# Projection of 12500 items in 24 blocks of 512 columns and one of 212, in place of 25 of 500, with the split mix kept in the weights' buffer

## The chip, the cores and the metric

One Trainium2 chip, all eight of its cores. Each core computes 128 of the 1024 rows of the batch with the same program and shares nothing with the others but the memory. The metric is the device time, in microseconds (us), of the slowest core in one execution.

## What is computed

```python
mask = (sequence_ids != 0)[..., None]
gathered = item_embeddings[jnp.clip(sequence_ids - 1, 0)]      # 1024 x 200 x 512
pooled = jnp.where(mask, gathered, 0.0).sum(axis=1) / jnp.maximum(mask.sum(axis=1), 1)
user_rep = pooled @ W_rec.T + b_rec
retrieved = item_embeddings[retrieved_indices].mean(axis=1)    # 50 per row
gate = jax.nn.sigmoid(jnp.concatenate([user_rep, retrieved], 1) @ gate_W.T + gate_b)
fused = gate * user_rep + (1.0 - gate) * retrieved
logits = fused @ proj_W.T + proj_b                             # 1024 x 12500
```

All is float32. There are 12500 items, the hidden size is 512.

## The kernel before

**Counts and the embedding stage.** Nothing is gathered. From the ids the kernel first builds, for each of its 128 rows, the counts of all items (`make_tables`, L629), and then multiplies these counts by the whole embedding table. The table comes in 49 units of 128x1024 (two tiles of 128 items by 512), `raw<-emb`. ScalarE (ACT) rounds each unit to float32r, `high` (`split_high`, L342); VectorE (DVE) subtracts, `low` (`split_low`, L531); TensorE (PE) multiplies both by the counts, which ACT and DVE write to `weight` (`retr_weight` L334, `hist_weight` L525): 8 matmuls of 512 columns for one unit (`sum_unit`, L643), 392 in all.

**The small stage.** Pooled rows are turned, multiplied by `W_rec` (L700) and by the gate's weights (L711, L717), 32 matmuls of 128 columns each; DVE forms the mix, `fused` above, and splits it into `mix_high` and `mix_low` (L606 to L609), buffers of their own.

**The projection.** `proj_W` comes in 50 units of 128x1000, two to a block of 500 items: unit one has the weights of the hidden quarters k = 0 and 1, unit two those of k = 2 and 3. The same splits by ACT and DVE write `high` and `low`, a ring of four slots (`PARTS`). For each quarter k PE issues three matmuls into the block's PSUM bank (L736 to L738): mix_high by high, mix_high by low, mix_low by high. So a block is 12 matmuls of 500 columns. The last of the 25 blocks is cut into two halves of 250 columns in two banks, each with 12 matmuls of 250, so that the first half can be taken out and stored while PE works on the second (`pieces`, `take_half`).

The bias is split into three bf16 parts, goes through a DRAM buffer (`store_bias`, `load_bias`, L348 and L355), and is added by a matmul of three rows, `ones` by `bias_row` (`add_bias`, L658), for four blocks at a time; these four use different rows of the array. ACT takes finished blocks out of PSUM into `stage` (`take_logits`, L364) and issues a store for every two blocks on its own DMA queue (L382), and for each half of the last (L376).

**What sets the order.** The order on each engine is that of the code. ACT issues, for block n, the two splits of block n + 2, between them the store of the pair before, and then the take of block n. A split waits for `unit_used`, that is until PE has released the slot four units before. DVE's split follows ACT's. PE waits for `low_ready` before each quarter k. The loads are issued by SP, in the order of `load_order`, into 16 slots of `raw` and 8 of `raw_extra`; a load waits until the slot's last content was split.

The buffers of the later stages lie where those of the counts were (`EARLY`); `SPARE` is padding, so that `wgate_sb`, which is loaded early, lies behind them.

Of the kernel before, what the change touches and what calls it, by code (L numbers as in the profile page):

```python
# [49 lines left out]
NCOL = 500  # L50
NBLK = ITEMS // NCOL
# [5 lines left out]
BIAS_COLS = -(-NBLK // QUARTERS) * NCOL  # L57
# [17 lines left out]

STORES = [sum(i % STAGE == s for i in list(range(NBLK // 2)) + 2 * [NBLK // 2]) for s in range(STAGE)]
assert ROWS == P and TILE_IDS <= P and HI % 2 == 0 and BIAS_P * BIAS_N == ITEMS and TAIL < PARTS
# [5 lines left out]
SPARE = EARLY - 4 * (EXTRA * 2 * HID + STAGE * 2 * NCOL + 2 * HID + 7 * KT * ROWS)  # L83
# [47 lines left out]
def build(nc, ids, emb, w_rec, b_rec, w_gate, b_gate, w_proj, b_proj, out):  # L131
    bias_dram = nc.dram_tensor("bias_dram", (3, ITEMS), BF16, kind="Internal").ap()
    with ExitStack() as ctx:
# [44 lines left out]
        with ExitStack() as later:  # L178
# [9 lines left out]
            mix_high = sb("mix_high", [P, KT, ROWS], F32R, later)  # L188
            mix_low = sb("mix_low", [P, KT, ROWS], F32R, later)
# [4 lines left out]


# [15 lines left out]
        def width(u):  # L211
            return 2 * HID if u < E_UNITS else 2 * NCOL
# [53 lines left out]
        half_done = sem("half_done")  # L266
# [41 lines left out]
        def _(act):  # L308
# [42 lines left out]
            def load_bias():  # L351
                act.wait_ge(bias_stored, 16)
                for r in range(QUARTERS):
                    blocks = bias_dram.rearrange("j (n c) -> j n c", c=NCOL)[:, r::QUARTERS, :]
                    act.dma_start(bias_row[QUARTER * r:QUARTER * r + 3, 0:blocks.shape[1] * NCOL], blocks)\  # L355
                        .then_inc(bias_loaded, 16)

            def take_logits(n):
# [5 lines left out]
                nc.scalar.activation(stage[:, s, half * NCOL:(half + 1) * NCOL], logits[n % 8],  # L364
                                     ACT.Copy).then_inc(block_taken, 1)

            def take_half(half):

                n, s = NBLK - 1, NBLK // 2 % STAGE
                act.wait_ge(half_done, half + 1)  # L370
                if half == 0:
                    act.wait_ge(stored[s], 16 * (n // 2 // STAGE))
                bank, cols = pieces(n)[half]
                nc.scalar.activation(stage[:, s, cols], logits[bank][:, cols], ACT.Copy).then_inc(block_taken, 1)
                act.wait_ge(block_taken, NBLK + half)
                act.dma_start(out[:, n * NCOL + cols.start:n * NCOL + cols.stop], stage[:, s, cols])\  # L376
                    .then_inc(stored[s], 16)

            def store(first, blocks):
                s = first // 2 % STAGE  # L380
                act.wait_ge(block_taken, first + blocks)
                act.dma_start(out[:, first * NCOL:(first + blocks) * NCOL],  # L382
                              stage[:, s, 0:blocks * NCOL]).then_inc(stored[s], 16)
# [231 lines left out]
        def _(pe):  # L615
# [33 lines left out]
            def add_bias(first):  # L649

                for n in range(first, min(first + QUARTERS, NBLK)):
                    if n >= len(logits):

                        pe.wait_ge(block_taken, n - len(logits) + len(pieces(n)))
                    rows = slice(QUARTER * (n % QUARTERS), QUARTER * (n % QUARTERS) + 3)
                    col = n // QUARTERS * NCOL
                    for bank, cols in pieces(n):
                        nc.tensor.matmul(logits[bank][:, cols], ones[rows, :],  # L658
# [125 lines left out]
```

## Time and profile before

| what | value |
|---|---|
| median of 3 runs | 212.09 us (211.92 to 212.38) |
| the profiled execution's own time | 212.28 us |
| its span on the slowest core (core 3), first to last instruction | 210.5 us |
| spans of the eight cores | 209.2 to 210.5 us |
| PE busy | 191.5 us (91%) |
| DVE busy | 164.0 us (78%) |
| ACT busy | 157.8 us (75%) |
| DMA, mean over the span | 292 GB/s |

The own time is 1.8 us more than the span: what lies before the first and after the last instruction. Busy times of PE overlap, since a matmul's record reaches from its start to its drained end; so the price of a matmul in a dense stretch is read from the distance of the starts, not from the mean duration. A row's name is output<-inputs; two numbers such as 128x500 are partitions and elements.

### The profile page before, as it was taken

The page shows a single profiled execution, that of the slowest core. Times are in us where ns is not written, and L with a number is a line of the kernel's source. Part 1 is how long each engine was busy: PE and PEld are TensorE (multiplying, and loading weights), DVE is VectorE, ACT ScalarE, POOL GpSimd, SP SyncE. Part 2 cuts the span into 40 slices and gives each one's busy share as a digit, 9 for nine tenths or more (in the row PEclk, how much of TensorE's full clock was granted, in tenths as well). Part 3 has the DMA queues.
Part 4 walks back from the last instruction along what each step waited for, and adds up shares of the span by engine and source line. Part 5 has one row for each costly group of instructions (what it writes and reads, how often), then busy time and mean ns, then how long its engine had stood idle before and what let it go on. Part 6 is the DMA issues. An engine that isn't in the chain of part 4 may idle for free.

```text
span 210.5 us, 2987 instructions; the slowest of 8 cores (209.2 to 210.5 us)
## 1 busy us (share of the span) xinstructions
PE 191.5 (91%) x1097; PEld 158.5 (75%) x1097; DVE 164.0 (78%) x231; ACT 157.8 (75%) x217; POOL 1.4 (1%) x9
## 2 busy tenths in 40 slices
PE   0275798999999999999999999999999999999994
PEld 0274685878888888888888879978878787878784
DVE  4999994987798877777777734678878888887860
ACT  2689989877777777777777636268888888888861
POOL 2000000000000000000000000000000000000000
PEclk9999769999999999999999999999999999999999
DMA  3999999999999999999999999948999999993223
GB/s 90 321 340 311 343 321 311 346 341 331 315 307 337 317 291 299 313 336 327 316 321 321 332 339 327 324 151 225 338 347 313 335 325 312 296 340 160 97 100 146
DMA packets 17604, 61.38 MB, mean 292 GB/s; under 512 B 2666, under 2 KB 3125, under 8 KB 17333
## 3 DMA queue, kind: packets, MB, share of 16 engines
q1 hardware_dynamic: 15106, 54.63, 80.7%
q10 hardware_dynamic: 2483, 6.55, 7.9%
q8 instruction: 9, 0.15, 0.2%
q14 instruction: 6, 0.05, 0.1%
HBM read 54.70 MB, written 6.47 MB: 291 GB/s over the span
## 4 chain that ended last, share of the span: by engine, by line
PE 84%; DVE 11%; ACT 2%; issue 1%; DMA 1%; DVEq 0%; ACTq 0%
PE psum L643 40%; PE psum L736 11%; PE psum L738 11%; PE psum L737 11%; PE psum L629 4%; DVE lo_word L502 3%; DVE hi_word L492 3%; DVE lo_word L518 2%; PE psum L717 2%; PE psum L711 2%; PE psum L700 2%; DMA raw_ids<-ids 1%; PE psum L658 1%; DVE hi_word L511 1%; ACT high L342 1%
## 5 line engine op out<-in xcount | busy, mean ns | idle before, releaser
L342 ACT ACTIVATE high<-raw 128x1024 fp32r<-128x1024 f32 (+1 forms) x81 | 85.2, 1052 | 25.1 <-PE psum L643 19.1
L531 DVE TENSOR_TENSOR low<-raw,high 128x1024 fp32r<-128x1024 f32 (+1 forms) x81 | 98.1, 1211 | 7.1 <-ACT high L342 5.8
L643 PE MATMUL psum<-high,weight 128*128 128x512 f32 x196 | 76.6, 391 | 0.3 <-DVE low L531 0.3
L643 PE MATMUL psum<-low,weight 128*128 128x512 f32 x196 | 76.3, 389 | 0.0
L643 PEld LDWEIGHTS psum<-high,weight 128*128 128x128 f32 x196 | 36.8, 188 | 8.7 <-DVE low L531 0.8
L643 PEld LDWEIGHTS psum<-low,weight 128*128 128x128 f32 x196 | 36.8, 188 | 7.5
L736 PE MATMUL psum<-high,mix_high 128*128 128x500 f32 (+1 forms) x104 | 40.3, 387 | 0.0
L738 PE MATMUL psum<-high,mix_low 128*128 128x500 f32 (+1 forms) x104 | 39.6, 381 | 0.0
L737 PE MATMUL psum<-low,mix_high 128*128 128x500 f32 (+1 forms) x104 | 39.5, 379 | 0.0
L629 PE MATMUL psum<-hi_word,lo_word 125*128 125x98 fp8e5 x256 | 17.1, 239 | 15.6 <-DVE lo_word L518 14.5
L629 PEld LDWEIGHTS psum<-hi_word,lo_word 125*128 125x128 fp8e5 x256 | 15.9, 116 | 16.6 <-issue 10.7
L525 DVE CAST weight<-counts 128x256 fp32r<-128x256 uint8 x49 | 14.3, 292 | 17.3 <-ACT high L342 15.0
L531 DVE TENSOR_TENSOR low<-raw_extra,high 128x1000 fp32r<-128x1000 f32 x18 | 21.5, 1200 | 5.5 <-ACT high L342 5.1
L736 PEld LDWEIGHTS psum<-high,mix_high 128*128 128x128 f32 x104 | 19.5, 188 | 5.2 <-issue 1.3
L342 ACT ACTIVATE high<-raw_extra 128x1000 fp32r<-128x1000 f32 x18 | 18.6, 1039 | 5.7 <-PE psum L738 4.4
L738 PEld LDWEIGHTS psum<-high,mix_low 128*128 128x128 f32 x104 | 19.5, 188 | 3.7
L737 PEld LDWEIGHTS psum<-low,mix_high 128*128 128x128 f32 x104 | 19.6, 188 | 3.5
L334 ACT ACTIVATE weight<-counts 128x256 fp32r<-128x256 uint8 x49 | 19.6, 401 | 0.0
L319 ACT ACTIVATE counts<-psum 128x784 uint16<-128x784 f32 (+1 forms) x17 | 12.9, 784 | 3.1 <-PE psum L629 3.1
L364 ACT ACTIVATE stage<-psum 128x500 f32<-128x500 f32 x24 | 13.7, 570 | 1.1 <-PE psum L738 1.1
L328 ACT ACTIVATE hi_word<-hi_word,word_shift,word_factor 128x980 uint16<-128x980 uint16 (+2 forms) x10 | 10.2, 1025 | 1.2 <-DVE hi_word L492 1.2
L502 DVE TENSOR_TENSOR lo_word<-lo_ramp,lo_runs 128x2048 uint16<-128x2048 uint16 (+2 forms) x10 | 10.1, 1006 | 0.0
(66 smaller groups left out, 69.7 us busy)
## 6 DMA issues: line engine op xcount, KB each, us to landing
raw<-emb SPq DMA_DIRECT2D x49, 512.0 KB, 14.1
raw<-w_proj SPq DMA_DIRECT2D x32, 500.0 KB, 17.2
raw_extra<-w_proj SPq DMA_DIRECT2D x18, 500.0 KB, 14.1
logits<-stage ACTq DMA_DIRECT2D x12, 500.0 KB, 7.9
wgate_sb<-w_gate SPq DMA_DIRECT2D x1, 2048.0 KB, 19.3
wrec_sb<-w_rec SPq DMA_DIRECT2D x1, 1024.0 KB, 18.7
logits<-stage ACTq DMA_DIRECT2D x2, 125.0 KB, 2.3
raw_ids<-ids SPq DMA_DIRECT2D x1, 128.0 KB, 2.6
```

The lines of the kernel that those rows point to most:

```text
L319: nc.scalar.activation(counts[:, :, first:stop], table[:, i % TABLE_SLOTS, 0:stop - first, 0:HI].rearrange("p b h -> p h b"), ACT.Copy).th ...
L334: nc.scalar.activation(weight[:, u % PARTS, :, 1, :], count_bytes[:, 2 * u:2 * u + 2, 1, :], ACT.Copy).then_inc(retr_weight_ready, 1)
L342: nc.scalar.activation(high[:, u % PARTS, 0:width(u)], raw_of(u)[:, 0:width(u)], ACT.Copy).then_inc(high_ready, 1)
L364: nc.scalar.activation(stage[:, s, half * NCOL:(half + 1) * NCOL], logits[n % 8], ACT.Copy).then_inc(block_taken, 1)
L502: nc.vector.tensor_tensor(lo_word[:, g % ONEHOTS, 0:cols.stop - cols.start, :].rearrange("p c (a b) -> p c a b", b=DUP), lo_ramp[:, :].rea ...
L525: nc.vector.tensor_copy(weight[:, u % PARTS, :, 0, :], count_bytes[:, 2 * u:2 * u + 2, 0, :])\
L531: nc.vector.tensor_tensor(low[:, u % PARTS, 0:width(u)], raw_of(u)[:, 0:width(u)], high[:, u % PARTS, 0:width(u)].bitcast(F32), ALU.subtract)\
L629: last = nc.tensor.matmul(table[:, i % TABLE_SLOTS, j, 0:HI], lo_bytes[0:TILE_IDS, g % ONEHOTS, half * SIDE + r, :], hi_bytes[0:TILE_IDS, ...
L643: last = nc.tensor.matmul(to, weight[:, u % PARTS, t, which, :], part[:, u % PARTS, t * HID:(t + 1) * HID], start=tile == 0 and part is hi ...
L736: nc.tensor.matmul(to, mix_high[:, k, :], w_high, start=False, stop=False)
L737: nc.tensor.matmul(to, mix_high[:, k, :], w_low, start=False, stop=False)
L738: last = nc.tensor.matmul(to, mix_low[:, k, :], w_high, start=False, stop=k == KT - 1)
```

## The change

The block width `NCOL` goes from 500 to 512, one whole PSUM bank in float32. There are still 25 blocks, of which the last has 212 columns (`LAST_COLS`) and is no longer cut into halves: it takes 12 matmuls of 212 in place of 24 of 250. A unit of `proj_W` has 1024 elements to a partition, the last two have 424; in DRAM each unit has rows of 1024. All offsets within a unit, `t * cols`, follow. The bias rows are loaded by five DMAs in place of four. The last three blocks are stored one by one. `mix_high` and `mix_low` lose their own buffers and become views of slots 0 and 1 of `weight`, whose last use as the counts' weights lies before the small stage.

```diff
-NCOL = 500
-NBLK = ITEMS // NCOL
+NCOL = 512
+NBLK = -(-ITEMS // NCOL)
+LAST_COLS = ITEMS - (NBLK - 1) * NCOL
...
-def pieces(n):
-    if n < NBLK - 1:
-        return [(n % 8, slice(0, NCOL))]
-    return [(n % 8, slice(0, NCOL // 2)), ((n + 1) % 8, slice(NCOL // 2, NCOL))]
+def block_cols(n):
+    return NCOL if n < NBLK - 1 else LAST_COLS
...
-            mix_high = sb("mix_high", [P, KT, ROWS], F32R, later)
-            mix_low = sb("mix_low", [P, KT, ROWS], F32R, later)
...
+        mix_high, mix_low = (weight[:, slot, :, :, :].rearrange("p t w b -> p (t w) b") for slot in (0, 1))
...
-            return 2 * HID if u < E_UNITS else 2 * NCOL
+            return 2 * HID if u < E_UNITS else 2 * block_cols((u - E_UNITS) // 2)
...
-                sp.dma_start(raw_of(u)[:, 0:width(u)], src).then_inc(raw_loaded[raw_slot(u)], 16)
+                sp.dma_start(raw_of(u)[:, 0:width(u)], src[:, 0:width(u)]).then_inc(raw_loaded[raw_slot(u)], 16)
...
+                whole = bias_dram[:, 0:(NBLK - 1) * NCOL].rearrange("j (n c) -> j n c", c=NCOL)
                 for r in range(QUARTERS):
-                    blocks = bias_dram.rearrange("j (n c) -> j n c", c=NCOL)[:, r::QUARTERS, :]
-                    act.dma_start(bias_row[QUARTER * r:QUARTER * r + 3, 0:blocks.shape[1] * NCOL], blocks)\
-                        .then_inc(bias_loaded, 16)
+                    act.dma_start(bias_row[QUARTER * r:QUARTER * r + 3, 0:NBLK // QUARTERS * NCOL],
+                                  whole[:, r::QUARTERS, :]).then_inc(bias_loaded, 16)
+                act.dma_start(bias_row[0:3, NBLK // QUARTERS * NCOL:], bias_dram[:, (NBLK - 1) * NCOL:])\
+                    .then_inc(bias_loaded, 16)
...
-                    if w == 2 * n + PARTS and n >= 2 and n % 2 == 0:
+                    if w == 2 * n + PARTS and n >= 2 and n % 2 == 0 and n < NBLK - 1:
                         store(n - 2, 2)
-                if n < NBLK - 1:
-                    take_logits(n)
-            take_half(0)
-            take_half(1)
+                take_logits(n)
+                if n >= NBLK - 3:
+                    store(n, 1)
...
-                for p, (bank, cols) in enumerate(pieces(n)):
-                    for k in range(KT):
...
+                cols, to = block_cols(n), logits[n % 8][:, 0:block_cols(n)]
+                for k in range(KT):
...
+                    w_high, w_low = (part[:, u % PARTS, t * cols:(t + 1) * cols] for part in (high, low))
```

On PE, where block 23 ends and the last block begins: before, the last matmuls of block 23 and the first two quarters of the 24 matmuls of 250 columns.

```order
L736 MATMUL psum<-high,mix_high 128x500
L737 MATMUL psum<-low,mix_high 128x500
L738 MATMUL psum<-high,mix_low 128x500
L736 MATMUL psum<-high,mix_high 128x250
L737 MATMUL psum<-low,mix_high 128x250
L738 MATMUL psum<-high,mix_low 128x250
```

The same place in the changed program; `weight` is what the rows call the mix now.

```order
L722 MATMUL psum<-high,weight 128x512
L723 MATMUL psum<-low,weight 128x512
L724 MATMUL psum<-high,weight 128x512
L722 MATMUL psum<-high,weight 128x212
L723 MATMUL psum<-low,weight 128x212
L724 MATMUL psum<-high,weight 128x212
```

The triple of 250 columns stands there 8 times before (two halves by four quarters), that of 212 now 4 times. All other triples keep their number and their place.

On ACT, the end of the program, from the first split of the last block on; before:

```order
L342 ACTIVATE high<-raw_extra 128x1000
L382 DMA logits<-stage 128x1000
L342 ACTIVATE high<-raw_extra 128x1000
L364 ACTIVATE stage<-psum 128x500 x2
L382 DMA logits<-stage 128x1000
L374 ACTIVATE stage<-psum 128x250
L376 DMA logits<-stage 128x250
L374 ACTIVATE stage<-psum 128x250
L376 DMA logits<-stage 128x250
```

And now:

```order
L341 ACTIVATE high<-raw_extra 128x424
L372 DMA logits<-stage 128x1024
L341 ACTIVATE high<-raw_extra 128x424
L365 ACTIVATE stage<-psum 128x512
L372 DMA logits<-stage 128x512
L365 ACTIVATE stage<-psum 128x512
L372 DMA logits<-stage 128x512
L365 ACTIVATE stage<-psum 128x212
L372 DMA logits<-stage 128x212
```

The number of instructions and of stores is the same. The store of blocks 22 and 23 together has become one store behind each of them, and the two halves of the last block have become one take and one store.

## Rows read from the trace of the kernel before

**Rows 1.** The page: the slowest core, PE's clock in 40 slices.
```profile
span 210.5 us, 2987 instructions; the slowest of 8 cores (209.2 to 210.5 us)
...
PEclk9999769999999999999999999999999999999999
```

**Rows 2.** The chain of waits in order of time: start, us, what.
```profile
43.71 76.31 PE psum L643 x336
...
128.60 3.57 PE psum L711 x32
```

**Rows 3.** Stretches: busy of each engine (x instructions), clock, DMA share, GB/s.
```profile
190.00:200.00 10.00, 10.00 (x45) 7.91 (x44) 8.44 (x8) 8.87 (x12) 0.00 (x0) 1.00 0.29 120
...
40.00:110.00 70.00, 70.00 (x312) 57.80 (x311) 56.97 (x86) 52.74 (x77) 0.00 (x0) 1.00 0.99 320
145.00:200.00 55.00, 55.00 (x251) 43.59 (x250) 46.74 (x40) 48.04 (x59) 0.00 (x0) 1.00 0.84 283
```

**Rows 4.** PE in order of time, projection: first and last of 43 starts; then bias.
```profile
154.70 0.39 PE L738 MATMUL psum<-high,mix_low 128*128 128x500 f32 x1
...
164.22 0.39 PE L738 MATMUL psum<-high,mix_low 128*128 128x500 f32 x1
164.55 0.39 PE L658 MATMUL psum<-bias_row,ones 3*128 3x500 bf16 x4
164.87 0.49 PE L736 MATMUL psum<-high,mix_high 128*128 128x500 f32 x1
```

**Rows 5.** PE in order of time, embedding stage: first and last of 26 starts.
```profile
60.00 0.39 PE L643 MATMUL psum<-high,weight 128*128 128x512 f32 x1
...
65.67 0.39 PE L643 MATMUL psum<-low,weight 128*128 128x512 f32 x1
```

**Rows 6.** PE in order of time, the end: the last bias, first and last matmul of 250.
```profile
198.73 0.38 PE L658 MATMUL psum<-bias_row,ones 3*128 3x250 bf16 x2
199.04 0.49 PE L736 MATMUL psum<-high,mix_high 128*128 128x500 f32 x1
...
204.58 0.28 PE L736 MATMUL psum<-high,mix_high 128*128 128x250 f32 x1
...
207.27 0.28 PE L738 MATMUL psum<-high,mix_low 128*128 128x250 f32 x1
```

**Rows 7.** Groups by shape: busy, mean ns, idle before and its releaser.
```profile
L531 DVE TENSOR_TENSOR low<-raw,high 128x1024 fp32r<-128x1024 f32 x49 | 59.7, 1218 | 0.0
L342 ACT ACTIVATE high<-raw 128x1024 fp32r<-128x1024 f32 x49 | 51.9, 1060 | 19.1 <-PE psum L643 19.1
L531 DVE TENSOR_TENSOR low<-raw,high 128x1000 fp32r<-128x1000 f32 x32 | 38.4, 1201 | 7.1 <-ACT high L342 5.8
```

**Rows 8.** DVE in order of time, one block of the projection: idle in brackets.
```profile
173.15 2.51 DVE L531 TENSOR_TENSOR low<-raw_extra,high 128x1000 fp32r<-128x1000 f32 x2 [0.21 <-ACT high L342]
```

**Rows 9.** ACT in order of time, the same block.
```profile
173.39 1.04 ACT L342 ACTIVATE high<-raw_extra 128x1000 fp32r<-128x1000 f32 x1 [0.27 <-PE psum L738]
```

**Rows 10.** ACT in order of time, where the bias rows are loaded.
```profile
96.15 0.42 ACTq L355 DMA_DIRECT2D bias_row<-bias_dram  x1
96.67 1.06 ACT L342 ACTIVATE high<-raw 128x1024 fp32r<-128x1024 f32 x1 [0.59 <-PE psum L643]
...
98.34 1.06 ACT L342 ACTIVATE high<-raw 128x1024 fp32r<-128x1024 f32 x1 [0.30 <-PE psum L643]
```

**Rows 11.** ACT in order of time, the end.
```profile
204.78 0.59 ACT L364 ACTIVATE stage<-psum 128x500 f32<-128x500 f32 x1 [1.14 <-PE psum L738]
205.40 0.34 ACTq L382 DMA_DIRECT2D logits<-stage  x1
...
207.58 0.38 ACT L374 ACTIVATE stage<-psum 128x250 f32<-128x250 f32 x1 [1.01 <-PE psum L738]
207.99 0.34 ACTq L376 DMA_DIRECT2D logits<-stage  x1
```

More of the change, by code:

```diff
@@ L56 @@
 QUARTER = P // QUARTERS
-BIAS_COLS = -(-NBLK // QUARTERS) * NCOL
+BIAS_COLS = NBLK // QUARTERS * NCOL + LAST_COLS
 E_UNITS = HI // 2
@@ L74 @@
 STAGE = 3
-STORES = [sum(i % STAGE == s for i in list(range(NBLK // 2)) + 2 * [NBLK // 2]) for s in range(STAGE)]
-assert ROWS == P and TILE_IDS <= P and HI % 2 == 0 and BIAS_P * BIAS_N == ITEMS and TAIL < PARTS
+STORES = [sum(i % STAGE == s for i in list(range(NBLK // 2)) + [NBLK // 2 - 1, NBLK // 2]) for s in range(STAGE)]
+assert NBLK % QUARTERS == 1 and ROWS == P and TILE_IDS <= P and HI % 2 == 0 and BIAS_P * BIAS_N == ITEMS and TAIL < PARTS
 assert SEQ < RETR_WEIGHT and TOPK < RETR_WEIGHT
@@ L363, in take_logits @@
                     act.wait_ge(stored[s], 16 * (n // 2 // STAGE))
-                nc.scalar.activation(stage[:, s, half * NCOL:(half + 1) * NCOL], logits[n % 8],
+                nc.scalar.activation(stage[:, s, half * NCOL:half * NCOL + block_cols(n)], logits[n % 8][:, 0:block_cols(n)],
                                      ACT.Copy).then_inc(block_taken, 1)
[L367 to L377, printed above, removed]
             def store(first, blocks):
@@ L381, in store @@
                 act.wait_ge(block_taken, first + blocks)
-                act.dma_start(out[:, first * NCOL:(first + blocks) * NCOL],
-                              stage[:, s, 0:blocks * NCOL]).then_inc(stored[s], 16)
+                half, cols = first % 2, sum(block_cols(n) for n in range(first, first + blocks))
+                act.dma_start(out[:, first * NCOL:first * NCOL + cols],
+                              stage[:, s, half * NCOL:half * NCOL + cols]).then_inc(stored[s], 16)
             act.wait_ge(ramps_ready, 2)
@@ L652, in add_bias @@
                     if n >= len(logits):
-                        pe.wait_ge(block_taken, n - len(logits) + len(pieces(n)))
+                        pe.wait_ge(block_taken, n - len(logits) + 1)
                     rows = slice(QUARTER * (n % QUARTERS), QUARTER * (n % QUARTERS) + 3)
                     col = n // QUARTERS * NCOL
-                    for bank, cols in pieces(n):
-                        nc.tensor.matmul(logits[bank][:, cols], ones[rows, :],
-                                         bias_row[rows, col + cols.start:col + cols.stop], start=True, stop=False)
+                    nc.tensor.matmul(logits[n % 8][:, 0:block_cols(n)], ones[rows, :],
+                                     bias_row[rows, col:col + block_cols(n)], start=True, stop=False)
             pe.wait_ge(ramps_ready, 2)
@@ L726, in _ @@
                     add_bias(n + QUARTERS // 2)
[L727 to L742 removed]
+                cols, to = block_cols(n), logits[n % 8][:, 0:block_cols(n)]
+                for k in range(KT):
+                    u, t = E_UNITS + (n * KT + k) // 2, k % 2
+                    if n == 0:
+                        pe.wait_ge(mix_ready, k + 1)
+                    pe.wait_ge(low_ready, u + 1)
+                    w_high, w_low = (part[:, u % PARTS, t * cols:(t + 1) * cols] for part in (high, low))
+                    nc.tensor.matmul(to, mix_high[:, k, :], w_high, start=False, stop=False)
+                    nc.tensor.matmul(to, mix_high[:, k, :], w_low, start=False, stop=False)
+                    last = nc.tensor.matmul(to, mix_low[:, k, :], w_high, start=False, stop=k == KT - 1)
+                    if t == 1:
+                        last.then_inc(unit_used, 1)
 def kernel(**inputs):
```

26 lines of the change are left out of this document (7 added, 19 removed).

## The prediction, made before the change was run

> **What bounds the kernel now.** I read the page first: the slowest core's span is 210.5 us, the other cores lie within 1.3 us of it, and PE's clock is at its full level, 2.4 GHz, but for two slices near the start [rows 1]. The chain of waits comes next: its longest piece is PE alone, 336 matmuls of the embedding stage in 76.31 us, with nothing between them [rows 2]. The stretches say the same of the projection: from 145 to 200 us PE is busy for all 55.00 us, DVE for 46.74, ACT for 48.04 [rows 3]. So in both long stages PE sets the end, and the change, which touches the projection and the tail behind it, is worth what it takes from PE's queue there and from the tail.
>
> **The price of a matmul** is the distance between starts. In the projection 42 matmuls of 500 columns begin between 154.70 and 164.22 us: 9.52/42 = 0.2267 us each [rows 4]. In the embedding stage 25 matmuls of 512 columns begin between 60.00 and 65.67 us: 5.67/25 = 0.2268 us [rows 5]; the chain's 76.31/336 = 0.2271 agrees [rows 2]. This is the view on which all rests: 512 columns cost the same as 500. Twelve columns more should take 12/2.4 = 5 ns of streaming; the trace shows 0.1 to 0.4 ns. The halves of the last block: 24 matmuls of 250 columns, the first start at 204.58 and the last at 207.27, so 2.69/23 = 0.1170 us each [rows 6].
>
> **The change, part by part.**
>
> (a) *24 blocks of 12 matmuls, 500 to 512 columns.* The 288 matmuls keep their number. I price them by the embedding stage, whose matmuls have the same type, size and partitions, each with a weight load of its own, and write PSUM at the same rate: 288 x (0.2268 - 0.2267) = +0.03 us; by the chain's mean, 288 x 0.0004 = +0.12. I take +0.05. The upper bound is 288 x 5 ns = +1.44 us, if the twelve columns are paid in full on top of the price of 500; that is the first rival.
>
> (b) *The last block, 24 matmuls of 250 to 12 of 212.* Removed: 24 x 0.1170 = 2.81 us. Added: 12 matmuls of a size that the trace does not have. From below: 250's price less 38 columns at 2.4 GHz, 117.0 - 15.8 = 101.2 ns. From above: 250's own price, 117.0. Near both there is a stretch of 32 matmuls of 128 columns in 3.57 us, 111.6 ns each [rows 2], though 128 columns stream in half the time of 250: something else than columns holds them, and it would hold 212 as well. I take 112 ns: 1.34 us, so -1.46 us (bounds: 12 x 101.2 gives -1.59, 12 x 117.0 gives -1.40).
>
> A rule of the Trainium skill names that floor. TensorE: Matmul & The Clock Gate, section LDWEIGHTS (loading the stationary operand), puts a weight load at its columns divided by 1.2 GHz, an estimate of 107 ns for 128 columns, whatever the matmul behind it; by that the block would be 1.28 us and (b) -1.53. The trace's 111.6 ns agrees to within 5 ns.
>
> (c) *The last bias.* The group before the end is two matmuls of 250 into two banks from the same rows of the array: 198.73 to 199.04, 0.31 us [rows 6]. Four of 500, from four groups of rows, take 164.55 to 164.87, 0.32 us [rows 4]: they run beside each other and two of 250 one behind the other. Now it is one of 212: less one of 250 (about 0.10 us) and 38 columns, so -0.12 us (bounds 0 and -0.2). The six other groups grow by 5 ns each: +0.03.
>
> (d) *The tail.* Before, the last matmul begins at 207.27, ACT's take at 207.58 for 0.38 us, the store is issued at 207.99 [rows 11], and the span ends at 210.5. With 212 columns for 250: the matmul ends 16 ns sooner; the take, 0.59 us for 500 and 0.38 for 250, is 0.03 shorter; the store has 0.85 in place of 1 KB to a partition, some 0.03. Together -0.08 (bounds 0 and -0.15). Is the tail free when it starts? ACT takes block 23 some 0.2 us after its last matmul and issues its store 0.62 us after that, as at 204.78 and 205.40, for 0.34 us: done 1.16 us after block 23. The last block's matmuls take 1.34 us, its take starts 0.2 to 0.3 later: ACT is ready. The store in front of the last is half as large as the one of 205.40.
>
> (e) *Costs that lie beside PE.* ACT's split has 1060 ns for 1024 elements, DVE's 1218 against 1201 for 1000 [rows 7]. A block before: DVE works 2.51 us and idles 0.21 [rows 8]; it gets some 0.035 us more. ACT idles 0.27 before a split, always for PE's release of the slot [rows 9]. From ACT's start at 173.39 to DVE's end at 173.15 + 2.51 = 175.66 are 2.27 us, plus about 0.3 from the release to the start; PE meanwhile has three other units, 18 matmuls, 4.08 us. So each unit is ready some 1.5 us before PE asks, and 40 ns of that go. Cost 0; without that cover it would be 50 x 0.04 = 2 us. The fifth bias DMA: the one at 96.15 holds ACT for 0.42 us, the split behind it is late by 0.14, and the next, at 98.34, is on PE's beat again [rows 10]; one more makes it late by 0.56, against the 1.5 us and more of cover: 0. Loads: as many bytes as before; by 190 to 200 us the transfers have fallen to 120 GB/s [rows 3], the loads are over and the last blocks lie in SBUF: 0. Storing the last blocks singly moves no store later: 0.
>
> (f) *The mix in `weight`.* DVE writes the same bytes, PE loads the same 128 columns; in the embedding stage it loads from this very buffer at the price above. The waits in the program are the same. Cost 0; no reason for a gain either, bounds +-0.05.
>
> Sum: +0.05 - 1.46 - 0.12 + 0.03 - 0.08 = **-1.58 us**. The profiled execution's own 212.28 becomes 210.70; it stands 0.19 over the median of 212.09, so the median becomes 210.51: I say 210.5. A measurement of this kernel can tell about 0.2%, 0.42 us, from no change.
>
> **Rivals.**
>
> *The twelve columns are paid.* If the 18 ns by which a matmul of 500 exceeds 500/2.4 = 208.3 belong to the projection (a wait on `low_ready` at each quarter, the take and the stores beside it) and not to the size 500, then 512 costs 213.3 + 18.4 = 231.7 ns: 288 x 5.0 = +1.44, and the median ends at 211.95, no change. For it: nothing in the trace says why 500 should cost 544 cycles; 250, with the same waits, pays 117.0 - 104.2 = 12.8 ns only. That last speaks against it too, and the embedding stage's 512 pays 13.5 with 0.99 of the DMAs busy beside it [rows 3]. A rule of the Trainium skill is on its side: by TensorE: Matmul & The Clock Gate, Back-to-back issue gap, matmuls are N/2.4 plus 2.5 ns apart; 12500 columns x 12 are the same before and after, twelve matmuls fewer save 0.03 us, and the sum would be about -0.2 with (c) and (d). The rows show 13 to 18 ns where it has 2.5. Chance 0.09.
>
> *Part of them is paid*, 2 ns each, +0.6: 211.1. This lies inside the range below.
>
> *DVE becomes the bound (slower).* Place: the projection, where DVE idles least, 0.21 us in 2.72. If its subtraction of 1024 elements, with other addresses of `raw_extra` and `high` read at the same time, took 1.46 us from one to the next in place of 1.255, a block would last 2.92: 23 x 0.2 = 4.6, less the 1.5 us of cover, gives +3.1, in all +1.5: 213.6 us. It decides from 1.36 us a piece on (half a block), and makes the kernel slower than before by over 0.2% from about 1.44. Against it: 49 pieces of the very size 1024 have a mean of 1218 ns [rows 7]. Chance 0.03.
>
> *The change does not shorten PE's queue*, since something else holds the last block: the units of 212 arrive late, or the take waits for a slot of `stage`. Then most of (b) is a wait: 211.8 us. The splits of these units are half as long as before, so little speaks for it. Chance 0.02.
>
> **How the numbers follow.** The forecast has a chance of 0.86. Its own bounds: all low ends, 0 - 1.59 - 0.2 - 0.15, give -1.94, 210.15; the high ends with 2 ns paid in a part of the matmuls give some 211.0. The scatter of medians is about 0.2. The range 210.1 to 211.4 takes in these and what is half way to the first rival, and leaves out the rest. Faster by over 0.2% means under 211.67: the forecast, 0.86. Within 0.2%: the first rival and the last, with a rest, 0.10. Slower: 0.04.
>
> **What would show it.** In the profile after: (a) starts in the projection 0.2268 us apart, a block 2.72 us as before; 0.2317 means the first rival. (b) 12 starts of 212 columns, 0.101 to 0.117 apart, 1.3 us for the block. (c) from the last bias to the next matmul about 0.2 us. (d) from the last matmul's start to the end of the span 3.1 to 3.2 us. (e) no idle of PE on `low`, DVE's pieces at 1218 ns. The prediction is wrong if the projection's matmuls are not at the embedding stage's price, or if PE waits for DVE in it.

## The result

| | before | changed | ratio |
|---|---|---|---|
| median, first comparison (20 runs each) | 212.00 us | 211.07 us | 0.9959 (95%: 0.9946 to 0.9971) |
| median, repeated on one chip (22 and 6 runs) | 212.02 us | 211.01 us | 0.9953 (0.9936 to 0.9970) |
| profiled execution, own time | 212.28 us | 210.65 us | |
| its span on the slowest core | 210.5 us | 208.9 us | |

The change makes the kernel faster, by 0.9 us to 1.0 us in the medians, where 1.58 was forecast. 211.07 lies inside the forecast's range, 0.57 us over its value. That the profiled execution stands at 210.65, beside the forecast's 210.70, is an accident of one execution: the 20 runs have 211.07 in their middle and reach from 210.28 to 212.27. One of the 22 runs of the kernel before, 223.99 us, was in the slower state that some executions show, and counts in no ratio or mean below.

The page of the changed kernel: the span, PE's clock in 40 slices, and two groups of instructions.

```profile
span 208.9 us, 2961 instructions; the slowest of 8 cores (207.4 to 208.9 us)
...
PEclk9999769999999999999999999999999999999999
...
L520 DVE TENSOR_TENSOR low<-raw,high 128x1024 fp32r<-128x1024 f32 x81 | 98.8, 1221 | 6.7 <-ACT high L341 6.0
...
L722 PE MATMUL psum<-high,weight 128*128 128x512 f32 (+1 forms) x100 | 39.4, 394 | 0.0
```

PE's projection (L722 to L724) waits for nobody: idle 0.0. DVE's pieces have 1221 ns [rows 7: 1218 and 1201]. The clock is as in [rows 1]. The stretches, with their columns as in [rows 3]:

```profile
145.00:200.00 55.00, 55.00 (x249) 43.45 (x248) 47.42 (x39) 48.73 (x58) 0.00 (x0) 1.00 0.83 282
190.00:200.00 10.00, 10.00 (x45) 7.97 (x44) 8.33 (x8) 9.12 (x11) 0.00 (x0) 1.00 0.26 106
```

PE is still busy in all of the projection, and the transfers are as far along at the end. Now PE in order of time on core 5: 28 steps of the undisturbed flow; then the end of one block, the bias for four blocks, and the block behind it.

```profile
145.22 0.39 PE L723 MATMUL psum<-low,weight 128*128 128x512 f32 x1
...
151.56 0.39 PE L724 MATMUL psum<-high,weight 128*128 128x512 f32 x1
...
164.38 0.39 PE L724 MATMUL psum<-high,weight 128*128 128x512 f32 x1
164.70 0.39 PE L646 MATMUL psum<-bias_row,ones 3*128 3x512 bf16 x4
165.02 0.50 PE L722 MATMUL psum<-high,weight 128*128 128x512 f32 x1
165.36 0.40 PE L723 MATMUL psum<-low,weight 128*128 128x512 f32 x1
165.59 0.40 PE L724 MATMUL psum<-high,weight 128*128 128x512 f32 x1
165.83 0.40 PE L722 MATMUL psum<-high,weight 128*128 128x512 f32 x1
...
167.90 0.39 PE L722 MATMUL psum<-high,weight 128*128 128x512 f32 x1
```

6.34/28 = 0.2264 us in the flow: 512 columns at the price of 500 [rows 4]. But the twelve steps behind the bias take 167.90 - 165.02 = 2.88 us, where twelve of the flow take 2.72, and only 0.11 of this excess is the first step. Before, such a block took 2.82. The end:

```profile
199.06 0.26 PE L646 MATMUL psum<-bias_row,ones 3*128 3x212 bf16 x1
199.25 0.50 PE L722 MATMUL psum<-high,weight 128*128 128x512 f32 x1
...
204.84 0.26 PE L722 MATMUL psum<-high,weight 128*128 128x212 f32 x1
...
206.05 0.27 PE L724 MATMUL psum<-high,weight 128*128 128x212 f32 x1
```

The first and the last of twelve starts of 212 columns: 1.21/11 = 0.110 us apart. The last bias is 0.19 us ahead of the next matmul [rows 6: 0.31]. ACT at the end:

```profile
206.36 0.35 ACT L365 ACTIVATE stage<-psum 128x212 f32<-128x212 f32 x1 [0.73 <-PE psum L724]
206.74 0.34 ACTq L372 DMA_DIRECT2D logits<-stage  x1
```

From the last matmul's start to the store's issue are 0.69 us [rows 6, 11: 0.72].

From the starts of all matmuls, block by block (core 5 in both; the projection as a whole differs by at most 0.05 us on the other cores):

| PE, us | before | changed | difference |
|---|---|---|---|
| first bias to last matmul's start | 71.59 | 70.39 | -1.20 |
| a block of the undisturbed flow | 2.720 | 2.720 | 0 |
| the seven blocks behind a bias group, together | | | +0.35 |
| the first bias, the second block and the blocks ahead of the other groups | | | +0.05 |
| the block ahead of the last bias | 3.127 | 3.004 | -0.12 |
| last block, first to last start | 2.690 | 1.215 | -1.48 |

One thing stands outside the projection. From the embedding stage's first matmul with `low` to the first bias, PE takes 101.76 us where it took 101.70 (the cores lie at 101.74 to 101.79 and 101.69 to 101.72). DVE's last split ahead of `pooled` now has 1024 elements for 1000. The rows of before, DVE and then PE (core 3):

```profile
121.18 1.20 DVE L531 TENSOR_TENSOR low<-raw_extra,high 128x1000 fp32r<-128x1000 f32 x1 [0.61 <-ACT high L342]
122.29 0.87 DVE L592 TENSOR_SCALAR pooled<-psum,recip 128x256 f32<-128x256 f32 x2
...
122.33 0.39 PE L643 MATMUL psum<-low,weight 128*128 128x512 f32 x1
122.83 0.83 PE L692 MATMUL psum<-ident,pooled 128*128 128x128 f32 x4
```

And of the changed kernel (core 5):

```profile
121.13 1.23 DVE L520 TENSOR_TENSOR low<-raw_extra,high 128x1024 fp32r<-128x1024 f32 x1 [0.59 <-ACT high L341]
122.27 0.87 DVE L581 TENSOR_SCALAR pooled<-psum,recip 128x256 f32<-128x256 f32 x2
...
122.26 0.39 PE L632 MATMUL psum<-low,weight 128*128 128x512 f32 x1
122.80 0.83 PE L680 MATMUL psum<-ident,pooled 128*128 128x128 f32 x4
```

Against PE's last matmul ahead of it, `pooled` starts 0.04 us earlier before and 0.01 later now: the step of 24 elements is not hidden there, since PE has nothing to do until it has `pooled`.

### The profile page after: what moved, and what is told of

Its sections match the earlier page's. It is cut to its first block, busy times and chain, and to the rows that moved or that the text cites. A ratio compares the mean times of both kernels' runs of the same rounds, so it can differ in the third digit from the quotient of the medians.

```text
span 208.9 us, 2961 instructions; the slowest of 8 cores (207.4 to 208.9 us)
## 1 busy us (share of the span) xinstructions
PE 190.5 (91%) x1084; PEld 157.1 (75%) x1084; DVE 163.9 (78%) x231; ACT 157.6 (75%) x216; POOL 1.4 (1%) x9
## 4 chain that ended last, share of the span: by engine, by line
PE 84%; DVE 11%; ACT 2%; issue 1%; DMA 1%; DVEq 0%; ACTq 0%
PE psum L632 41%; PE psum L722 11%; PE psum L724 11%; PE psum L723 11%; PE psum L618 4%; DVE lo_word L491 3%; DVE hi_word L481 3%; DVE lo_word L507 2%; PE psum L705 2%; PE psum L699 2%; PE psum L688 2%; DMA raw_ids<-ids 1%; PE psum L646 1%; DVE hi_word L500 1%; ACT high L341 1%
## 5 line engine op out<-in xcount | busy, mean ns | idle before, releaser
L341 ACT ACTIVATE high<-raw 128x1024 fp32r<-128x1024 f32 x81 | 85.8, 1060 | 24.5 <-PE psum L632 19.2
L520 DVE TENSOR_TENSOR low<-raw,high 128x1024 fp32r<-128x1024 f32 x81 | 98.8, 1221 | 6.7 <-ACT high L341 6.0
L632 PEld LDWEIGHTS psum<-high,weight 128*128 128x128 f32 x196 | 36.8, 188 | 8.7 <-DVE low L520 0.8
L632 PEld LDWEIGHTS psum<-low,weight 128*128 128x128 f32 x196 | 36.8, 188 | 7.5
L722 PE MATMUL psum<-high,weight 128*128 128x512 f32 (+1 forms) x100 | 39.4, 394 | 0.0
L724 PE MATMUL psum<-high,weight 128*128 128x512 f32 (+1 forms) x100 | 38.6, 386 | 0.0
L723 PE MATMUL psum<-low,weight 128*128 128x512 f32 (+1 forms) x100 | 38.5, 385 | 0.0
L520 DVE TENSOR_TENSOR low<-raw_extra,high 128x1024 fp32r<-128x1024 f32 (+1 forms) x18 | 20.7, 1156 | 5.4 <-ACT high L341 5.1
L722 PEld LDWEIGHTS psum<-high,weight 128*128 128x128 f32 x100 | 18.8, 188 | 5.3 <-issue 1.1
L341 ACT ACTIVATE high<-raw_extra 128x1024 fp32r<-128x1024 f32 (+1 forms) x18 | 17.9, 1002 | 5.9 <-PE psum L724 4.7
L724 PEld LDWEIGHTS psum<-high,weight 128*128 128x128 f32 x100 | 18.8, 188 | 3.9
L723 PEld LDWEIGHTS psum<-low,weight 128*128 128x128 f32 x100 | 18.8, 188 | 3.6
L365 ACT ACTIVATE stage<-psum 128x512 f32<-128x512 f32 (+1 forms) x25 | 14.3, 571 | 2.3 <-PE psum L724 2.3
```

Of the source, the lines that this page charges most:

```text
L341: nc.scalar.activation(high[:, u % PARTS, 0:width(u)], raw_of(u)[:, 0:width(u)], ACT.Copy).then_inc(high_ready, 1)
L365: nc.scalar.activation(stage[:, s, half * NCOL:half * NCOL + block_cols(n)], logits[n % 8][:, 0:block_cols(n)], ACT.Copy).then_inc(block_t ...
L520: nc.vector.tensor_tensor(low[:, u % PARTS, 0:width(u)], raw_of(u)[:, 0:width(u)], high[:, u % PARTS, 0:width(u)].bitcast(F32), ALU.subtract)\
L632: last = nc.tensor.matmul(to, weight[:, u % PARTS, t, which, :], part[:, u % PARTS, t * HID:(t + 1) * HID], start=tile == 0 and part is hi ...
L722: nc.tensor.matmul(to, mix_high[:, k, :], w_high, start=False, stop=False)
L723: nc.tensor.matmul(to, mix_high[:, k, :], w_low, start=False, stop=False)
```

## The experiments

**The same again, and the mix in buffers of its own.** The first question was whether the mix in `weight` does anything. `own_mix` is the changed kernel with that part undone.

> The changed kernel as it is, timed again beside the kernel before. Theory A (restart): in dense flow matmuls of 500 and of 512 columns are both 0.2267 us apart, but the eleven or so that follow a restart of PE (the start of the projection and each bias group) pay the twelve columns, some 5 ns each, so that a block behind a bias group lasts 2.875 us in place of 2.820. PE's projection is then 1.2 us shorter (from first bias to last matmul: 71.59 before, 70.4 now), the kernel 1.2 to 1.6 us. Rival B (noise only): the 0.9 us of the first measurement is what PE gives, and the stretch of PE will show it: 70.7. Rival C (the cost lies before the projection, in the small stage): the stretch from the first matmul of the embedding stage to the first bias grows by more than 0.3 us from 102.0.

The ratio is in the table above; PE's projection took 70.37 to 70.44 us and the embedding stage up to the first bias 102.05 to 102.10. So theory A holds for PE, and B and C fall; but the kernel's gain, 1.01 us, is short of the 1.2 to 1.6 that A gave it.

> The changed kernel with mix_high and mix_low in buffers of their own, as before. Theory A: nothing moves; the block behind a bias group keeps 2.875 us, others 2.720, time within 0.1 us of the changed kernel. Rival D (weight loads from the counts' weight buffer are what costs after a bias group): that block falls back to 2.820 us, six of them give 0.33 us, and the kernel is faster than the changed one by that.

```diff
+            mix_high = sb("mix_high", [P, KT, ROWS], F32R, later)
+            mix_low = sb("mix_low", [P, KT, ROWS], F32R, later)
...
-        mix_high, mix_low = (weight[:, slot, :, :, :].rearrange("p t w b -> p (t w) b") for slot in (0, 1))
```

212.13 us, ratio 1.0002 (0.9992 to 1.0012): the whole gain is gone. PE in order of time:

```profile
149.21 0.39 PE L723 MATMUL psum<-high,mix_high 128*128 128x512 f32 x1
149.44 0.39 PE L724 MATMUL psum<-low,mix_high 128*128 128x512 f32 x1
...
152.00 0.39 PE L723 MATMUL psum<-high,mix_high 128*128 128x512 f32 x1
```

Twelve steps take 2.79 us, 232.5 ns each in place of 226.7, with the same columns and the same weights' size; nobody is waited for. The projection takes 71.63 us. So both theories fell, and with them my belief that 512 columns cost what 500 do wherever the mix lies: what the block of 212 gains, the other 24 lose.

**The mix alone.** `before_mix` is the kernel before with the mix in slots 0 and 1 of `weight` and 500 columns as ever (the same two lines, the other way round).

> The kernel before (blocks of 500, the last in two halves) with only the mix moved into slots 0 and 1 of weight. Seen in the run with the mix in buffers of its own: with those, matmuls of 512 are 232.6 ns apart, with the mix in weight 226.7. Theory G (the place of the stationary operand costs each matmul of the projection some 12 to 14 cycles of 2.4 GHz, 5 to 6 ns): the 500s fall from 226.7 to 221.7 ns, a block from 2.720 to 2.660 us, 24 blocks 1.44 us, the halves from 117.0 to about 111.6, 0.13 us: PE's projection 70.0 us, the kernel 1.5 us faster than before, all of it without any change of the block's width. Rival H (there is a floor of 544 cycles for both widths when the mix is in weight, and only 512 gains by the move): blocks stay at 2.720 us, time as before.

212.00 us against 212.20, ratio 0.9992 (0.9981 to 1.0004). A block takes 2.70 us:

```profile
149.07 0.38 PE L736 MATMUL psum<-high,weight 128*128 128x500 f32 x1
...
149.74 0.39 PE L736 MATMUL psum<-high,weight 128*128 128x500 f32 x1
...
150.42 0.39 PE L736 MATMUL psum<-high,weight 128*128 128x500 f32 x1
...
151.09 0.39 PE L736 MATMUL psum<-high,weight 128*128 128x500 f32 x1
...
151.77 0.38 PE L736 MATMUL psum<-high,weight 128*128 128x500 f32 x1
```

The rows are the first matmul of each quarter: three matmuls take 0.67 us in quarters 0 and 2, and 0.68 in 1 and 3. The projection takes 71.34 us, 0.25 less. The move does something by itself, but less than theory G said (2.66 a block), and less than the kernel's time can show. The width alone brings 0.0 us, the mix alone 0.2 at an interval that reaches past zero, both together 0.9 to 1.0: they are not two gains that add up.

**What about the place?** Either its distance from `high` and `low`, or its offset. In the built program `weight` begins at byte 114816 of a partition, and the two buffers of 16384 bytes ahead of it, `high` and `low`, at 82048 and 98432: all three leave 128 when divided by 256. The own buffers of `own_mix` begin at a multiple of 256; those of the kernel before leave 224. Three kernels put the own buffers near or far, at the one offset or the other (32 floats of padding ahead of them):

```diff
+        sb("pad", [P, 32], F32)
+        mix_high = sb("mix_high", [P, KT, ROWS], F32R)
+        mix_low = sb("mix_low", [P, KT, ROWS], F32R)
```

> The changed kernel (512) with the mix in buffers of its own right behind weight, at byte 123008 of the partition; in the run with own buffers they lay at 184576, in the changed kernel at 114816. Theory G1 (far or near): near is as good as in weight, blocks of 2.720 us. Theory G2 (it must be the very buffer, or lie at the same offset within 16 KB as high and low): 2.791.

> Own buffers in the far place, moved by 128 bytes to 184704, so that their addresses are 128 modulo 256 as those of weight, high and low are. Theory G1 (place): 2.791 us as in the far place without it. Theory G3 (offset modulo 256 of the two operands of TensorE): 2.720.

> Own buffers in the near place, moved by 128 bytes to 123136, 0 modulo 256. G1: 2.720 us. G3: 2.791.

| kernel | mix begins at | modulo 256 | twelve matmuls | projection | time, one run |
|---|---|---|---|---|---|
| changed | 114816 | 128 | 2.720 us | 70.39 us | 211.0 |
| mix_near | 123008 | 128 | 2.720 | 70.39 | 211.21 |
| mix_far_128 | 184704 | 128 | 2.720 | 70.39 | 211.63 |
| mix_near_0 | 123136 | 0 | 2.780 to 2.795, on core 5 2.800 | 71.63 to 71.66, on core 5 71.93 | 213.48 |
| own_mix | 184576 | 0 | 2.780 to 2.795 | 71.63 | 212.13 |

(For the changed kernel and `own_mix` the time is the median of the comparison above.) First and last of twelve steps on core 5, for `mix_far_128` and then `mix_near_0`:

```profile
148.85 0.39 PE L725 MATMUL psum<-low,mix_high 128*128 128x512 f32 x1
...
151.57 0.39 PE L725 MATMUL psum<-low,mix_high 128*128 128x512 f32 x1
```

```profile
149.12 0.39 PE L725 MATMUL psum<-low,mix_high 128*128 128x512 f32 x1
...
151.92 0.39 PE L725 MATMUL psum<-low,mix_high 128*128 128x512 f32 x1
```

Near or far makes no difference to PE; the offset decides. (One execution cannot rank the times; it is PE's starts, the same on all cores but one, that decide here.)

**Which offset?** `phases` is the changed kernel with the start of the stationary operand shifted from one group of four blocks to the next:

```diff
+                moving, still = [(0, 0), (0, 8), (0, 16), (0, 32), (0, 48), (0, 4)][max(0, n - 2) // 4]
```

> The changed kernel (512 columns, the mix in weight), in which TensorE loads the mix from a start that is shifted along the partition, by another amount in each group of four blocks: 0 floats in blocks 2 to 5, 8 in 6 to 9, 16 in 10 to 13, 32 in 14 to 17, 48 in 18 to 21, 4 after; the products of the shifted groups are of neighbouring data and so are left wrong. Own buffers 128 bytes off (32 floats) cost 71 us/1000 a block more (2.791 in place of 2.720). Theory K (the offset modulo 256 bytes between the stationary and the moving operand sets the price): the group with 32 gives 2.79, the others lie between, and one of them may be below 2.720. Rival L (the buffer's line matters only as a whole, not the read's start): all groups stay at 2.720.

`phases_both` does the same with 480 columns, which leave room to shift the moving operand too.

> As the last one, but with 480 columns used of each block (the rest of the product is left out) and both operands shifted, in floats (moving, stationary): (0,0) in blocks 2 to 5, (32,0) in 6 to 9, (32,32) in 10 to 13, (16,0) in 14 to 17, (16,16) in 18 to 21, (0,32) after. Theory K1 (the difference between the two starts counts): (32,32) and (16,16) cost what (0,0) does, (32,0) what (0,32) does, more by some 5 ns a matmul. Theory K2 (only the stationary operand's own address counts): (32,0) costs what (0,0) does, and (32,32) what (0,32) does. At 480 columns (0,0) should be about 512 + 32 - 32 = 512 cycles, 213.4 ns, 2.56 us a block; DVE needs 2.54, so PE may begin to wait for it.

Twelve matmuls of the undisturbed flow, in us:

| stationary shifted by (bytes) | 0 | 16 | 32 | 64 | 128 | 192 |
|---|---|---|---|---|---|---|
| 512 columns | 2.720 | 2.800 | 2.800 | 2.800 | 2.791 to 2.796 | 2.747 |

| moving, stationary shifted by (bytes) | 0, 0 | 128, 0 | 0, 128 | 128, 128 | 64, 0 | 64, 64 |
|---|---|---|---|---|---|---|
| 480 columns | 2.600 | 2.613 | 2.613 | 2.600 | 2.620 | 2.600 |

A shift of one of the two costs, the same shift of both costs nothing: what counts is the difference of the two starts. (Lined up, from here on, means that they agree modulo 256 bytes.) That it counts modulo 256 bytes is seen in `mix_far_128`, whose mix lies 102656 bytes behind `high`, 401 times 256 and no multiple of 512, and costs nothing. Two limits: the moving operand was shifted with 480 columns only, and there a shift costs 0.013 to 0.020 us a block, where it costs 0.03 to 0.08 with 512. And theory K said that the other offsets would lie between 0 and 128; 16 to 64 bytes cost more than 128. The rows of `phases`, 32 bytes off:

```profile
157.22 0.40 PE L728 MATMUL psum<-low,weight 128*128 128x512 f32 x1
...
160.02 0.40 PE L728 MATMUL psum<-low,weight 128*128 128x512 f32 x1
```

The 128 bytes of `phases` and the 128 of `own_mix` give the same price.

**Which width?** `widths_a` takes 500, 508, 504, 496, 480 and 448 columns of each block with all starts lined up (each matmul of 448 twice).

```diff
+                used = min(cols, [500, 508, 504, 496, 480, 448][max(0, n - 2) // 4])
```

> The changed kernel with fewer columns used in each group of four blocks, the halves of a unit still 512 apart and the mix in weight: 500 in blocks 2 to 5, 508 in 6 to 9, 504 in 10 to 13, 496 in 14 to 17, 480 in 18 to 21, 448 (each matmul twice) after; the columns behind are left without their product. Theory M (a matmul costs its columns plus 32 cycles as long as the operands lie well to each other): 500 gives 532 cycles, 221.7 ns, a block 2.660 us; 508 2.700, 504 2.680, 496 2.640. In the kernel before with the mix in weight a block of 500 was 2.700 us; there the second half of a unit starts at byte 2000, which is 208 modulo 256. Rival N (a floor of 544 cycles): 2.720 for all from 496 up.

| columns | 448 | 480 | 496 | 500 | 504 | 508 | 512 |
|---|---|---|---|---|---|---|---|
| twelve matmuls, us | 2.430 | 2.600 | 2.680 | 2.680 | 2.720 | 2.722 to 2.740 | 2.720 |
| cycles of 2.4 GHz each | 486 | 520 | 536 | 536 | 544 | 544 to 548 | 544 |

The rows for 500 and for 504 columns:

```profile
146.77 0.39 PE L725 MATMUL psum<-high,weight 128*128 128x500 f32 x1
...
149.45 0.39 PE L725 MATMUL psum<-high,weight 128*128 128x500 f32 x1
...
171.82 0.39 PE L726 MATMUL psum<-low,weight 128*128 128x504 f32 x1
...
174.54 0.39 PE L726 MATMUL psum<-low,weight 128*128 128x504 f32 x1
```

Neither theory of the expectation gives the whole row: the price rises in steps and not by the column, and 508 stands above 512. The 500 took 2.680 on six cores and 2.720 on cores 0 and 2, with the same addresses. On the six it answers the puzzle of the prediction, why 500 columns should cost as much as 512: lined up they don't. In the kernel before, no matmul was: the mix was 96 bytes off the first half of a unit (224 to 128), and the second half, which began at byte 2000 of it, 112 bytes off the mix. And `before_mix` had quarters 0 and 2 lined up and 1 and 3 not, and its rows show just that: four times 0.67 would be the 2.680, four times 0.68 the 2.720, and half of each is its 2.700. So the rival to the changed kernel is 500 columns with all quarters lined up, and no run has it. An estimate from these rows: 24 x 0.04 = 0.96 us of PE on six cores, and nothing on the two at 2.720, while the slowest core sets the time.

**The last block.** `whole_last` is the kernel before with the last 500 columns in one piece: one take, one store.

```diff
-    if n < NBLK - 1:
-        return [(n % 8, slice(0, NCOL))]
-    return [(n % 8, slice(0, NCOL // 2)), ((n + 1) % 8, slice(NCOL // 2, NCOL))]
+    return [(n % 8, slice(0, NCOL))]
```

> The kernel before with its last block of 500 columns undivided: 12 matmuls of 500 in place of 24 of 250, one take and one store. Theory A: PE 2.81 to 2.72 us, -0.09; the take 0.57 in place of 0.38 us, +0.19; a store of 256 KB in place of 128 KB in the tail, +0.3: in all 0.3 to 0.4 us slower than before. So the changed kernel's gain comes from the size 212 of the last block, not from its being whole. Rival F (small matmuls as such are what costs, or the second store and take hold the tail): not slower than before, down to 0.3 us faster.

212.43 us, ratio 1.0019 (1.0010 to 1.0029), 0.4 us slower. Theory A holds. PE reaches its last matmul 0.2 us earlier (71.38 to 71.41 us), and what follows takes more than that: from the last matmul's start to the end of the span are 3.51 to 3.82 us, before 2.98 to 3.62. So the gain at the end comes from the size of the last block. Whether 212 columns would still gain from halves, no run shows.

**Fewer breaks of PE's flow.** A group of four bias matmuls and what follows it cost 3.138 + 2.875 - 2 x 2.720 = 0.573 us. The four, beside each other, are 512/2.4 = 0.213; so some 0.36 is the break. `bias_six` adds the bias for six blocks at a time, `bias_seven` for seven:

```diff
-                if n % QUARTERS == QUARTERS // 2:
-                    add_bias(n + QUARTERS // 2)
+                if n % 7 == 4:
+                    add_bias(n, 7)
```

> The changed kernel with the bias of six blocks added at a time after the first four, so that PE breaks its flow five times in the projection and not seven. Theory A: a group of four costs 0.573 us over a plain block (0.418 in front, 0.155 behind), of which some 0.36 us is the break itself. Two groups fewer, two more rounds of bias matmuls of 0.213 us each in three groups: from 3.30 to 2.93 us in all, so 0.37 us faster than the changed kernel, PE's projection 70.0 us. If breaks cost only the array time of the bias (rival E), the six-block groups cost as much as they save and the time stays within 0.1 us.

210.49 us, ratio 0.9931 (0.9916 to 0.9946); the projection 69.96 us, 0.43 less than the changed kernel's, where theory A had 0.37.

> The changed kernel with the bias added to the first four blocks and then to seven at a time, directly ahead of blocks 4, 11 and 18 (4+7+7+7 = 25): four breaks of PE's flow of matmuls in place of seven (bias_six has five). If each break costs about 0.36 us beside its own matmuls (a group of four was 0.573 us over a plain block, of which 4 x 0.054 is array time), PE's projection, first bias to last matmul, falls from 70.39 us (changed kernel) and 69.96 (bias_six) to about 69.4 to 69.6, and the kernel is about 0.9 to 1.1 us faster than the changed one: some 210.1 us, ratio to before 0.990 to 0.992. Rival: a group of seven claims all but one of the banks at once, so PE waits ahead of blocks 4, 11 and 18 for the sum of the block before last to be taken out of its bank; the wait then eats the gain, and it is no faster than bias_six (210.5 us, 69.96).

210.57 us against 212.62 for the kernel before on that chip, ratio 0.9906 (0.9872 to 0.9941); the projection 69.39 us. Its page's first line, and PE around a group:

```profile
span 207.8 us, 2961 instructions; the slowest of 8 cores (206.9 to 207.8 us)
```

```profile
146.37 0.39 PE L724 MATMUL psum<-high,weight 128*128 128x512 f32 x1
146.69 0.61 PE L646 MATMUL psum<-bias_row,ones 3*128 3x512 bf16 x7
147.23 0.50 PE L722 MATMUL psum<-high,weight 128*128 128x512 f32 x1
```

PE does not wait for a bank: 147.23 - 146.69 is 0.54 us, and a group of six has 0.53. The first group of seven and the block behind it cost 3.351 + 2.875 - 5.440 = 0.786; less two rounds through the array, 0.427 us, this is again a break of 0.36. The blocks behind the other two groups take 2.836 and 2.859 where this one takes 2.875, so that their breaks are 0.32 and 0.34; those of `bias_six` are 0.34. The rival falls, and three groups less are worth 0.99 us of PE. By PE's queue it is the best kernel of these; by the ratios, whose intervals overlap, it can't be told from `bias_six`. On one chip `bias_six` has 210.49 where the changed kernel has 211.01, and there too the intervals overlap; it is PE's queue that says which is shorter.

A rule of the Trainium skill fits this price: TensorEngine Tiling (Array Packing), section Key Properties, says that a change of the tiling mode drains the engine. The bias uses four groups of 32 rows, the rest the whole array, and each group stands between two such changes. The runs show what the group costs, not that it is the drain; and a part of the price comes without such a change, behind the two matmuls of 100 rows in the embedding stage, whose rows stand in the next section.

## Why the prediction was right, and where it was not

- **(f), the mix in `weight`: cost 0, "no reason for a gain either". This step failed.** The move carries the gain: without it 212.13 us, with it 211.01 on the same chip. I looked at the bytes written and the columns loaded, which are the same, and not at where the two operands begin. The trace of before could have raised the question and not have answered it: it has 500 columns and 512 at the same price in two stages, and I took this as a property of the sizes. It is one of the starts: 512 lined up and 500 not.
- **(a), the price of the 288 matmuls.** In the flow it holds to the digit, 2.720 us a block, but for a reason that I didn't have: with the mix in `weight` the projection has the embedding stage's offsets. As a term of the sum it was mis-sized: +0.05 and, for the six groups, +0.03 forecast; +0.40 measured. The excess is what 512 columns, lined up, pay behind each break. The trace of before has it in the embedding stage, in rows that I did not take, where two small matmuls stand between (core 3):

```profile
43.27 0.39 PE L643 MATMUL psum<-low,weight 128*128 128x512 f32 x1
43.51 0.18 PE L678 MATMUL psum<-ones,mask 100*128 100x1 bf16 x1
...
43.57 0.47 PE L643 MATMUL psum<-high,weight 128*128 128x512 f32 x1
43.88 0.39 PE L643 MATMUL psum<-low,weight 128*128 128x512 f32 x1
44.12 0.40 PE L643 MATMUL psum<-high,weight 128*128 128x512 f32 x1
44.35 0.39 PE L643 MATMUL psum<-low,weight 128*128 128x512 f32 x1
44.58 0.40 PE L643 MATMUL psum<-high,weight 128*128 128x512 f32 x1
```

  Steps of 0.31, 0.24, 0.23, 0.23: after the first, five steps of 0.229 to 0.235, still above 0.227. I took 25 starts from the middle of the flow, and seven stretches of the projection begin anew.
- **(b), the last block: -1.48 measured, -1.46 forecast.** 110 ns a matmul of 212 columns, where I took 112: the 32 matmuls of 128 columns at 111.6 ns were the right neighbour.
- **(c), the last bias: -0.12, as forecast.** (d), the tail: 0.03 us less to the store's issue. From its issue to its landing the last store takes 1.85 to 2.49 us on the eight cores before (median 2.06), 1.71 to 2.85 in the changed kernel (1.96) and 1.72 to 3.26 in `after_again` (1.86): what the size gives is less than this scatter.
- **(e), costs beside PE:** 0 in the projection, as forecast. But the split ahead of `pooled` is not in the projection, and its 24 elements cost PE 0.05 us. I had looked for DVE's cover only where it is long.
- **The sum.** PE's queue and the stage ahead give -1.20 + 0.05, with the tail's forecast -0.08 this is -1.23. The medians show -0.93 and -1.01; the interval of the first, -0.61 to -1.14, ends short of it, that of the second, -0.64 to -1.36, takes it in. The spans of all cores on record for the repeated comparison show where a part stays: their mean falls by 1.51 us, from 209.61 to 208.10, but the slowest core stands 0.92 us above the mean where it stood 0.62, and 2.00 us lie outside its span where 1.81 did; -1.51 + 0.30 + 0.19 = -1.02. In the profiled execution of `after_again` the two slowest cores, both at 209.6, are the two whose last store took 3.24 and 3.26 us; the six others took 1.72 to 2.08. Why a store is at times so late is open, and so are the 0.3 us by which the mean fell further than the sum. The sum has no term for either.
- **The first rival**, twelve columns paid, 231.7 ns and 211.95 us, is what `own_mix` measured: 232.5 ns and 212.13 us. I gave it 0.09 on the strength of the embedding stage. (By the sum's own terms it gives 211.9, since +1.44 replaces the +0.05; and 0.09 and 0.02 are 0.11, not 0.10 with a rest.) It was true of the kernel that I thought I was pricing, and the part of the change that I called free kept it from coming true. Its reason was another, though: not the projection's waits, but its offsets. The formula of the Trainium skill that I set on its side, N/2.4 plus 2.5 ns, is the one that TensorE: Matmul & The Clock Gate, section Back-to-back issue gap, gives for a single matmul; for a stream of weight loads and matmuls it has about 131 ns at 512 columns. No flow of 512 columns went below 226.7 ns here; the measurement decides.
- **The second rival**, a part of the columns paid, 211.1, stands beside the measured 211.07 by luck: in the flow nothing is paid, and in the block behind a break nearly all is, 4.6 of 5 ns a matmul.
- **DVE as the bound, and the queue not shortened:** neither came; PE idles 0.0 on L722.

What lies behind the offset is open. It looks as if the stationary operand's reads and the moving operand's, which run at the same time, met in something that repeats every 256 bytes; this is argued, not shown. It speaks against the use that one would make of a statement of the Trainium skill, TensorE: Matmul & The Clock Gate, section Step-by-step: what each phase is for, that PE has two independent read ports and that loading the next weights takes no read bandwidth from the running matmul: `mix_near` and `mix_near_0` differ in 128 bytes of padding alone, and a matmul takes 226.7 ns in the one and on average 232.5 to 232.6 in the other, on core 5 233.2. The measurement decides, for float32r in these kernels. Open too are the steps of the widths, the two cores that had 2.720 for 500, the core that had 2.800 in `mix_near_0`, and the excess behind a break.

## What to carry to other kernels

When a matmul's price is carried from one stage to another, carry the starts of its two operands too, modulo 256 bytes, and measure behind a break as well as in the flow. In a dense flow of weight load and matmul in float32r, line both operands up: with 512 columns this was worth 1.2 us of PE's queue and 1.1 of the kernel's 212, by a buffer that was free; 128 bytes of padding did the same for PE. And count the breaks: a group of small matmuls of another shape costs 0.32 to 0.36 us beside its own work, so few large groups beat many small ones. What the queue gains on every core, the slowest of eight may not give back in full: here 1.5 us on the mean became 1.0.

## What the runs showed of the hardware

- The start of the stationary against that of the moving operand: 226.7 ns for 512 columns when they agree modulo 256 bytes, 233.3 at 16 to 64 bytes off, 232.6 at 128, 228.9 at 192. At 480 columns: 216.7, 217.7 at 128, and 218.3 with the moving operand 64 bytes on, which is 192 in this count.
- Lined up, the price rises in steps: 520 cycles for 480 columns, 536 for 496 and (on six cores of eight) 500, 544 for 504 and 512.
- After a break, a flow of 512 columns, lined up, needs up to a block to come to its price: 2.836 to 2.875 us for 2.720, of which the first step is 0.11. 500 columns that are not lined up pay the first step alone, 2.820. In `own_mix` the block behind a group takes 2.882 to 2.901 for 2.780 to 2.795, so without the lining up there is next to nothing behind the first step for 512 columns either.
- Seven bias matmuls in a row take 0.54 us to the next start, as six do; four take 0.32.
- From the third block on, PE's block times were the same on all eight cores to 0.01 us in the changed kernel, while the spans lay 1.5 us apart.
- A last store of 848 bytes to a partition landed 1.71 to 2.3 us behind its issue on most cores of the changed kernel, and 2.85 to 3.26 on three of sixteen.
